# Attention scores as 64-row halves, two heads side by side, with four score banks and a ring of three

**Profile.** How to read it: one execution, slowest core, us unless ns; L and a number is a source line. 1 busy time by engine, 2 the same in 40 slices (tenths; PEclk the granted TensorE clock), 3 DMA queues, 4 the chain that set the end, 5 groups by cost and what they waited for, 6 DMA issues and landing times.

```text
span 329.2 us, 7766 instructions; the slowest of 8 cores (313.7 to 329.2 us)
## 1 busy us (share of the span) xinstructions
PE 298.2 (91%) x2798; PEld 156.3 (47%) x2798; DVE 228.1 (69%) x608; ACT 189.3 (57%) x378; POOL 54.0 (16%) x117
## 2 busy tenths in 40 slices
PE   7875688899989999979989999998999999999974
PEld 6543344466445445544453534544445445453552
DVE  0562558576757887888878878888999999910053
ACT  1744034763375756536646566674676777789820
POOL 0037002450083000013001030000100000000032
PEclk9999587988888888888888888889999999999999
DMA  5998999789867720001000015000000000000000
GB/s 150 260 266 198 234 262 209 202 202 204 168 148 185 134 55 3 2 1 34 2 18 19 19 64 98 1 3 3 1 2 3 3 0 4 2 3 2 0 34 33
DMA packets 31621, 26.55 MB, mean 81 GB/s; under 512 B 3040, under 2 KB 30176, under 8 KB 31584
## 3 DMA queue, kind: packets, MB, share of 16 engines
q1 hardware_dynamic: 31584, 26.06, 32.8%
HBM read 18.62 MB, written 7.34 MB: 79 GB/s over the span
## 4 chain that ended last, share of the span: by engine, by line
PE 75%; issue 5%; SPq 5%; DVE 4%; ACT 4%; DMA 4%; POOL 1%; POOLq 0%; ACTq 0%; DVEq 0%
PE p_score L754 22%; PE p_out L778 22%; PE p_ring L729 14%; PE p_ring L787 5%; PE p_ring L709 3%; DMA k_parts<-parts 3%; PE p_score L758 2%; PE p_ring L699 2%; PE p_ring L827 2%; DMA q_stack<-q_parts 2%; PE p_ring L703 1%; SPq L623 1%; DVE unused L1016 1%; DVE strip_max L1008 1%; ACT parts L883 1%
## 5 line engine op out<-in xcount | busy, mean ns | idle before, releaser
L900 ACT ACTIVATE probs<-p_score 128x512 f32<-128x512 f32 x272 | 144.0, 598 | 52.9 <-PE p_score L754 38.8
L1008 DVE TENSOR_REDUCE strip_max<-p_ring 128x1 f32<-128x512 f32 x192 | 120.2, 683 | 17.5 <-PE p_ring L729 16.0
L754 PE MATMUL p_score<-q_stack,k_stack 128*128 128x256 bf16 (+3 forms) x640 | 97.5, 274 | 0.2
L1016 DVE CUSTOM_DVE_ANT_0 unused<-p_ring,late_strip 128x256 bf16<-128x256 f32 (+1 forms) x128 | 65.1, 554 | 26.8 <-PE p_ring L729 26.2
L778 PE MATMUL p_out<-probs,v_ext 128*17 128x256 f32 (+3 forms) x1280 | 81.6, 375 | 0.5
L754 PEld LDWEIGHTS p_score<-q_stack,k_stack 128*128 128x128 bf16 x640 | 55.2, 102 | 41.4 <-ACT probs L900 20.7
L729 PE MATMUL p_ring<-k_stack,q_stack 64*128 64x512 bf16 (+1 forms) x320 | 60.6, 395 | 8.7 <-DVE strip_max L1016 3.5
L778 PEld LDWEIGHTS p_out<-probs,v_ext 128*17 128x17 f32 x1280 | 28.6, 100 | 30.4 <-issue 7.8
L729 PEld LDWEIGHTS p_ring<-k_stack,q_stack 64*128 64x128 bf16 x320 | 15.3, 93 | 51.6 <-DVE strip_max L1008 17.5
L758 PE MATMUL p_score<-ident,late_keys 128*128 128x64 bf16 x256 | 32.1, 203 | 0.0
L551 POOL CAST max_parts<-neg_max 128x8 bf16<-128x8 f32 x12 | 2.3, 190 | 143.4 <-DVE neg_max L1027 143.2
(11 more groups left out here) (71 smaller groups left out, 209.1 us busy)
## 6 DMA issues: line engine op xcount, KB each, us to landing
k_stack<-k_parts SPq DMA_DIRECT2D x32, 192.0 KB, 6.3
k_parts<-parts SPq DMA_DIRECT2D x8, 512.0 KB, 6.6
q_stack<-q_parts SPq DMA_DIRECT2D x32, 96.0 KB, 4.4
x_keys_t<-in_x_t SPq DMA_DIRECT2D x4, 512.0 KB, 5.5
k_stack<-in_k_fixed SPq DMA_DIRECT2D x8, 256.0 KB, 5.7
q_parts<-parts SPq DMA_DIRECT2D x8, 256.0 KB, 6.6
x_queries_t<-in_xq_t SPq DMA_DIRECT2D x4, 256.0 KB, 6.4
q_stack<-in_q_fixed SPq DMA_DIRECT2D x8, 128.0 KB, 6.6
```

Of the source, the lines that this page charges most:

```text
L754: mm = pe.matmul(p_score[slot][:, at:at + cols], k_stack[:, e, jj, i * P:(i + 1) * P], q_stack[:, e, c, jj, q0:q0 + cols], start=True, sto ...
L900: act.activation(probs[n % PROB_SLOTS][:, first:first + cols], p_score[m % SCORE_SLOTS][:, 0:cols], ACT.Exp).then_inc(exp_done, 1)
L1008: dve.tensor_reduce(dst, p_ring[:, SLOT[item]], AX.X, ALU.max).then_inc(strips_free, 1)
L1016: dve.tensor_tensor_reduce(unused[len(diagonals) % len(unused)][:, 0:width], p_ring[:, SLOT[item], 0:width], late_strip[:, CH - width:], 1 ...
```

**Timings so far.**

| | before |
|---|---|
| median of 3 runs | 321.68 us (318.56 to 332.1) |
| the profiled execution, slowest core | 329.2 us span |
| spans of the 8 cores in it | 313.7 to 329.2 us |
| TensorE matmul busy | 298.2 us (91%) |
| VectorE busy | 228.1 us (69%) |
| ScalarE busy | 189.3 us (57%) |
| GpSimd busy | 54.0 us (16%) |
| chain that ended last | PE 75%: scores L754 22%, values L778 22%, strips L729 14% |

**Task.**

```python
x = L0_attn_x                      # (4, 2048, 256) f32, 16 heads of 16
x = layernorm(x + attn(x))         # causal, with an ALiBi bias
x = layernorm(x + ffn(x))          # weights rounded to -s, 0, s

def attn(x):
    q, k, v = split(x @ W_attn + b_attn)
    att = einsum('bqhd,bkhd->bhqk', q, k) / sqrt(16) / temperature
    att = att + slopes * (k_pos - q_pos)     # -inf where k_pos > q_pos
    y = einsum('bhqk,bkhd->bqhd', softmax(att), v)
    return y @ W_proj + b_proj
```

**Change tried.** The stack is laid out anew: head parity e now owns rows 64e to 64e+63 for both halves, and main and rest stand next to each other on the free axis. `scores` handles a tile of four heads at once: for each pair of heads it issues main for e=0, main for e=1, rest for e=0, rest for e=1, each with 64 rows, into two banks, one per parity. The causal masks of diagonal blocks are 64-row matmuls as well. Scores have four banks, used two at a time, and the ring has three. `LATER` and the planner's task for scores are new, so the order of work changes on every engine.

```diff
-RING = 4
-SCORE_SLOTS, PROB_SLOTS = 3, 4
+RING = 3
+SCORE_SLOTS, PROB_SLOTS = 4, 4
...
+MAIN_HALF, REST_HALF = 0, 1
+def fixed_row(e):
+    return HALF if e else HALF - FIXED_ROWS
+def product_row(e):
+    return HALF + FIXED_ROWS if e else 0
+def half_rows(e):
+    return slice(HALF * e, HALF * (e + 1))
...
+def bank_pieces(n, e):
+    cols = tile_columns(TILES[n][2]) // 2
+    return [(j, i, q0, width, at - e * cols) for j, i, q0, width, at in TILES[n][2] if j % 2 == e]
...
             def strips(p):
...
-                    row = half_row(e, True)
-                    mm = pe.matmul(banks[e][:, 0:width], q_stack[row:row + HALF, e, c, jj, t * P:(t + 1) * P],
-                                   k_stack[row:row + HALF, e, jj, s * CH:s * CH + width], start=True, stop=True)
+                    mm = pe.matmul(banks[e][:, 0:width], q_stack[half_rows(e), MAIN_HALF, c, jj, t * P:(t + 1) * P],
+                                   k_stack[half_rows(e), MAIN_HALF, jj, s * CH:s * CH + width], start=True, stop=True)
...
-            def scores(m):
-                n, first, _, pieces = SCORES[m]
+            def scores(n):
                 u, nth, _ = TILES[n]
                 c, g = UNITS[u]
-                slot = m % SCORE_SLOTS
                 if nth == 0:
                     pe.wait_ge(max_in[u % 2], MAX_LOADS * (u // 2 + 1))
-                if m >= SCORE_SLOTS:
-                    pe.wait_ge(exp_done, m - SCORE_SLOTS + 1)
-                for j, i, q0, cols, at in pieces:
-                    at -= first
-                    e, jj = j % 2, g * (HG // 2) + j // 2
-                    diagonal = i >= BLK * c
-                    mm = pe.matmul(p_score[slot][:, at:at + cols], k_stack[:, e, jj, i * P:(i + 1) * P], q_stack[:, e, c, jj, q0:q0 + cols],
-                                   start=True, stop=not diagonal)
-                    if diagonal:
-                        mm = pe.matmul(p_score[slot][:, at:at + SPAN], late_keys[:], ident[:, 0:SPAN], start=False, stop=True)
-                mm.then_inc(score_ready, 1)
+                if 2 * n + 1 >= SCORE_SLOTS:
+                    pe.wait_ge(exp_done, 2 * n + 1 - SCORE_SLOTS + 1)
+                banks = [p_score[(2 * n + e) % SCORE_SLOTS] for e in range(2)]
+                last = [None, None]
+                for pieces in zip(bank_pieces(n, 0), bank_pieces(n, 1)):
+                    for half in (MAIN_HALF, REST_HALF):
+                        for e, (j, i, q0, cols, at) in enumerate(pieces):
+                            jj = g * (HG // 2) + j // 2
+                            last[e] = pe.matmul(banks[e][:, at:at + cols], k_stack[half_rows(e), half, jj, i * P:(i + 1) * P],
+                                                q_stack[half_rows(e), half, c, jj, q0:q0 + cols],
+                                                start=half == MAIN_HALF, stop=half == REST_HALF and i < BLK * c)
+                    for e, (j, i, q0, cols, at) in enumerate(pieces):
+                        if i >= BLK * c:
+                            last[e] = pe.matmul(banks[e][:, at:at + SPAN], late_keys[half_rows(e)], ident[half_rows(e), HALF * e:HALF * e + SPAN], start=False, stop=True)
+                for mm in last:
+                    mm.then_inc(score_ready, 1)
...
             def values(n):
...
-                pe.wait_ge(exp_done, LAST_SCORES[n] + 1)
+                pe.wait_ge(exp_done, 2 * (n + 1))
...
             def exponentials(m):
-                n, first, cols, _ = SCORES[m]
+                n, e = divmod(m, 2)
+                cols = tile_columns(TILES[n][2]) // 2
+                first = e * cols
```

Of the planner's offsets, which shift when a kind of task is taken, these show the size of the edit; most of the others change too:

```diff
-    "mode": -100, "k": 700, "q": 1500, "v": 400, "split": 200, "evacuate": -450, "store": 650, "k_load": 1150,
+    "mode": 0, "k": -3650, "q": 250, "v": 850, "split": -7750, "evacuate": -1950, "store": 3600, "k_load": 200, "q_load": 2000,
```

More of the change, by code:

```diff
@@ L71, with at @@
 BANK = 512
-RING = 4
-SCORE_SLOTS, PROB_SLOTS = 3, 4
[L76 to L88, removed]
+RING = 3
[7 more added lines that the diff above has]
+    return slice(HALF * e, HALF * (e + 1))
 def unit_tiles(c):
-    tiles = [[(j, i, 0, CW, CW * j) for j in range(HG)] for i in range(BLK * c + 1)]
+    def at(j, cols):
+        return (j % 2 * (HG // 2) + j // 2) * cols
+    tiles = [[(j, i, 0, CW, at(j, CW)) for j in range(HG)] for i in range(BLK * c + 1)]
     d = BLK * c
-    tiles.append([p for j in range(HG) for p in ((j, d + 1, SPAN, CW - SPAN, CW * j), (j, d + 3, 3 * SPAN, SPAN, CW * j + CW - SPAN))])
-    tiles.append([(j, d + 2, 2 * SPAN, CW - 2 * SPAN, (CW - 2 * SPAN) * j) for j in range(HG)])
+    tiles.append([p for j in range(HG) for p in ((j, d + 1, SPAN, CW - SPAN, at(j, CW)), (j, d + 3, 3 * SPAN, SPAN, at(j, CW) + CW - SPAN))])
+    tiles.append([(j, d + 2, 2 * SPAN, CW - 2 * SPAN, at(j, CW - 2 * SPAN)) for j in range(HG)])
     return tiles
@@ L115, in tile_columns @@
     return sum(piece[3] for piece in tile)
[L119 to L123, removed]
+def bank_pieces(n, e):
+    cols = tile_columns(TILES[n][2]) // 2
+    return [(j, i, q0, width, at - e * cols) for j, i, q0, width, at in TILES[n][2] if j % 2 == e]
+assert all(0 <= p[4] and p[4] + p[3] <= BANK for n in range(len(TILES)) for e in range(2) for p in bank_pieces(n, e))
 SPLITS = [(kind, c, *o) for c in range(NCH) for kind, *o in (("k", 0), ("q",), ("k", 1))]
@@ L139 @@
 LATER = {
-    "mode": -100, "k": 700, "q": 1500, "v": 400, "split": 200, "evacuate": -450, "store": 650, "k_load": 1150,
[L141 to L146, removed]
+    "mode": 0, "k": -3650, "q": 250, "v": 850, "split": -7750, "evacuate": -1950, "store": 3600, "k_load": 200, "q_load": 2000,
+    "x_load": 2050, "strips": 300, "reduce": -400, "maximum": -15550, "max_split": -22000, "turn": 150, "max_copy": -3050,
+    "max_load": -13450, "scores": 550, "exp": 650, "values": 550, "copy_out": -3900, "turn_out": 650, "divide": -450, "residual_load": 9750,
+    "residual_bias": -5500, "y_turn": 750, "y_copy": -3650, "y": 700, "h_turn": 450, "h_copy": -3850, "f": 800, "add": -8050,
+    "deviation": 3000, "normalise": -150, "y_turn_last": 6750, "y_copy_last": 850, "y_last": -5400, "add_last": 5700,
+    "normalise_last": 5550, "h_turn_last": -16450, "h_copy_last": 1000, "f_last": -1250,
 }
@@ L179 @@
 HANDOVER = {"pe": 215, "act": 150, "dve": 135, "pool": 120}
-MODE = {"strips": "half", "values": "columns", "scores": "whole", "turn": "whole"}
+MODE = {"strips": "half", "values": "columns", "scores": "half", "turn": "whole"}
 LEAVE_NS = {"half": 107, "columns": 131, "whole": 108, "single": 60}
@@ L232, in work @@
         if u >= AHEAD:
-            before.append(("scores", FIRST_SCORES[u - AHEAD]))
+            before.append(("scores", FIRST_TILE[u - AHEAD]))
         loaded = [("k_load", c, stack_half(g)), ("q_load", c, stack_half(g)), ("load", f"fixed_rows{c}")]
@@ L248, in work @@
         task(("divide", u), "dve", 500, [("turn_out", u)] + ([("y_turn", QT * (c - 1) - 1)] if c >= 2 else []))
-    for m, (n, at, cols, pieces) in enumerate(SCORES):
-        u, k, tile = TILES[n]
+    for n, (u, k, tile) in enumerate(TILES):
         c, g = UNITS[u]
[L252 to L255, removed]
+        cols = tile_columns(tile)
+        masked = sum(SPAN for piece in tile if piece[1] >= BLK * c) // 2
+        task(("scores", n), "pe", (cols + masked) * BF16_NS + 3 * len(tile),
+             ([("exp", 2 * n + 1 - SCORE_SLOTS)] if 2 * n + 1 >= SCORE_SLOTS else []) + ([("scores", n - 1)] if n else []) + [("max_load", u)])
+        for e in range(2):
+            task(("exp", 2 * n + e), "act", cols // 2 * ACT_NS + 68, [("scores", n)] + ([("values", n - PROB_SLOTS)] if n >= PROB_SLOTS else []))
     for n, (u, k, tile) in enumerate(TILES):
@@ L258, in work @@
         c, g = UNITS[u]
-        task(("values", n), "pe", cols / HG * F32_NS + 20, [("exp", LAST_SCORES[n]), ("evacuate", "v", c, 1), ("ternary",)]
+        task(("values", n), "pe", cols / HG * F32_NS + 20, [("exp", 2 * n + 1), ("evacuate", "v", c, 1), ("ternary",)]
              + ([("values", n - 1)] if n else []) + ([("copy_out", u - 1)] if k == 0 and u else []))
@@ L387, in constants @@
     for e in range(2):
-        main, other = (fixed_row(e, half) - (HALF - FIXED_ROWS) for half in (True, False))
-        k_fixed[e, main:main + FIXED_ROWS] = alibi[e]
-        k_fixed[e, other:other + MAX_ROWS] = 1.0
+        first = fixed_row(e) - fixed_row(0)
+        k_fixed[MAIN_HALF, first:first + FIXED_ROWS] = alibi[e]
+        k_fixed[REST_HALF, first:first + MAX_ROWS] = 1.0
         for c in range(NCH):
-            q_fixed[e, main + c:main + FIXED_ROWS:NCH, c] = 1.0
+            q_fixed[MAIN_HALF, first + c:first + FIXED_ROWS:NCH, c] = 1.0
     late_keys, late_strip = [], []
@@ L396, in constants @@
         hidden = np.where(np.arange(P)[None, :] > token[:SPAN, None], NEG, 0.0)
-        late_keys.append(np.concatenate([hidden, np.zeros((P - SPAN, P))]).astype(bf16))
+        late_keys.append(np.concatenate([hidden, hidden]).astype(bf16))
```

(14 more changed lines are left out.)

**Outcome.** Slower: a run takes 3.9% more time than it did.

The changed kernel takes 332.72 us (median of 4 runs, 331.06 to 335.28), the kernel before 320.12 us beside it. The ratio is 1.039, with a 95% interval of 1.031 to 1.048: slower by 4%, some 12.6 us. In some executions of either kernel the cores of one die run at a lower granted clock and take some per cent longer, the profiled one of the kernel before among them; the ratios leave such executions out.

A forecast was written before the change was run, and what follows sets the result against it. TensorE was taken to set the pace where the change acts, with VectorE limiting the late part. Row halves and masks giving 18 us, less 7 us taken back, made 11 us less: 311 us, range 300 to 323 us.

The forecast's parts named there:

- What the smaller ring takes: Strip pairs waiting on three ring banks, scores claiming two together, and VectorE's late limit: 7 us taken back from the gain.
- What the row halves give back: Mid-kernel, three 0.10 us passages per TensorE round, about 50 rounds: 15 us at most; mask matmuls in pairs, 2 to 3 us.
- What bounds the kernel: TensorE sets the pace where the change acts; VectorE has 8 us to spare in 160 to 200 us.
- The price of a passage: On TensorE, passing between 64-row and 128-row matmuls costs 0.10 us, three times a round.
- The start hardly changes, and neither does the end: The start, the last 45 us without strips, and their ScalarE work hardly change.
- The other side: Three ring banks make each of 160 pairs wait 0.15 us, 24 us in all: about 328 us; slower by over 2%, chance 0.15.

**Why the prediction was wrong.**

The main cause of the slower time is the bank taken from the ring. With the order of work held on every engine, and row halves in both, four ring banks and three for scores took 311.1 us and three ring banks and four for scores took 341.2 us: 30.1 us. That order had been found for four ring banks. With an order of work found for each the difference was 14.8 us (326.0 against 311.1 us), and in the form of before, with 128-row scores, it was 17.8 us (337.6 against 319.8 us). Two orders with the same banks differ by 6.7 us, so the figures that set one order against another are uncertain by about as much; the 30.1 us is not.

I had forecast 311 us, 18 us from the row halves less 7 us for the ring. Two terms of that sum were mis-sized and a third was left out:

- **What the smaller ring takes: 7 us.** This step failed, and it turned a gain into a loss. The exchange of the bank cost 14.8 to 17.8 us with an order made for it, and 30.1 us without. I had seen the mechanism: a strip pair (the rough scores of two heads) takes two banks at once, and with three it must wait until the first reduction of the pair before is done. The size came out wrong because I took it, together with VectorE's limit, as a matter of the late part, where VectorE is nearly full. TensorE's order is fixed. When the strips can't start, the scores and values behind them don't start either, and VectorE's next strips come late as well. With one order held and only the ring changed from four banks to three, idle time ahead of the strips that ended with a reduction went from 36.0 us in 79 waits to 82.5 us in 149 (weight loads and matmuls both counted), and VectorE's waits for strips from 17.5 to 41.7 us.
- **What the row halves give back: 15 us, and 2 to 3 us more from the masks.** This step failed too, and by more: it is too much by 13 us. With everything else held, row halves took 5.0 us off with the ring of four (316.1 to 311.1 us) and 4.8 us with the ring of three (337.5 to 332.7 us). I had counted three passages between 64-row and 128-row matmuls in each of some 50 rounds of TensorE, 0.10 us each, as time of the kernel. A round can't get shorter than its four reductions on VectorE, 2.4 us at the 0.60 us that they are apart when nothing holds them up, and with 128-row scores and four ring banks VectorE was already busy 38.19 us between 160 and 200 us.
- **The order of work.** I gave it no term. The changed kernel in another order, with the same banks, took 326.0 us, so 6.7 us of its 332.7 us belong to the order that came with it. Even so it stays above the kernel before (ratio 1.019, 1.012 to 1.026).

The other steps:

- **What bounds the kernel.** I said that TensorE sets the pace where the change acts, and that VectorE has 8 us to spare between 160 and 200 us. The first held in part: on core 0 the chain that ended last was 69% TensorE. The second was read on a core with a granted clock of 0.81 in that stretch. On core 0, at 1.00, VectorE was busy 36.51 of 40 us, so it had 3.5 us to spare and not 8 us. In the changed kernel it is busy 37.42 us there, and a round of two strip pairs fell only from 2.77 to 2.58 us.
- **The price of a passage, 0.10 us.** Right: from a strip pair to the scores it was 0.32 us and is 0.23 us, at the same clock.
- **The start hardly changes, and neither does the end.** The first is wrong. Between 40 and 120 us VectorE did 49.4 us of work instead of 59.1 us, and with the order held the smaller ring alone took 10.2 us of its work out of the same stretch. The ring also carries the projections there. The end held: from the start of the last strips to the end of core 0 it is 42.0 us before and 42.7 us after.
- **The other side.** The way to a slower kernel that I named was this one: each of 160 strip pairs waits 0.15 us, 24 us in all, and the kernel ends at 328 us. I gave slower by over 2% a chance of 0.15. Measured with the order held it was 30.1 / 160 = 0.19 us a pair.

One way from the kernel before to the changed one adds up so: 319.8 us, less 3.7 us for another order of work and for scores that take their banks in pairs, still 128-row and with the banks of before (316.1), less 5.0 us for row halves (311.1), plus 14.8 us for the banks with an order made for them (326.0), plus 6.7 us for the order that the change has (332.7). The middle two steps can be set beside the forecast: the gain was 13 us too high and the price of the ring 8 us too low, and the two other steps, which the forecast left out, make 3 us together.

The Trainium skill, page TensorEngine Tiling (Array Packing), says under Gotcha 1: PSUM Pressure that "Different row tiles write to different PSUM banks". The changed kernel is built so, with two banks for every score tile; whether two row tiles could share one no run here shows. The same page says under PSUM Bottleneck that after a 4x speed-up of TensorE the PSUM copy may become the bottleneck. The trace shows the like at a far smaller speed-up: the round fell by 0.19 us only, to four reductions and their gaps.

What stays open: the banks were always moved together, one from the ring to the scores. No run had three in the ring and three for scores, so the gain of the fourth score bank isn't known by itself; the figures are for the exchange. The order of the changed kernel was not run with four ring banks either, so what the banks cost in that order is not known. How the loss between 40 and 120 us splits between strips and projections in the ring wasn't tried.

**What to carry to other kernels.**

A buffer given up by a pair of engines that feed each other is paid for by both, and in an engine with a fixed order also by the work queued behind the wait. Here a gain of 5 us on the matmuls was bought with a bank whose move cost 15 us or more. When producers take two buffers at a time, three buffers are one pair and a remainder, not one and a half pairs. Before a bank is moved, keep the old split and run the new form with it: row halves with four ring banks and three for scores took 311.1 us, the fastest of all. Read how much an engine has to spare at full clock: at 0.81 it looked like 8 us, at 1.00 it was 3.5 us. And when a change brings a new order of work with it, try the parts in one order, or the order's own effect (6.7 us between two orders of the changed kernel) is booked to the wrong part.

**What the runs showed of the hardware.**

- Going over from 64-row to 128-row matmuls costs TensorE about 0.09 us at full clock: 0.32 us from a strip pair to 128-row scores, 0.23 us to 64-row scores, while 512 columns at 2.4 GHz are 0.21 us. From a strip pair to values, which use 32-column tiles, it is 0.32 us in the changed kernel too, so that passage stays.
- Twice the matmuls and weight loads, each of 64 rows, cost nothing visible while two run side by side. With row halves and four ring banks, 8 matmuls of 256 columns took 0.43 us from their start to the next strip pair (180.62 to 181.05 us), which is 4 x 256 columns at 2.4 GHz.
- Reductions of 128x512 f32 out of PSUM that nothing holds up start 0.60 us apart on VectorE (eight in 4.87 us), though each is shown as 0.68 us long.
